# Four more blocks of a Chebyshev pass as plain 32-bit products, with turns of x1 among them

## The diff under test

PLAIN goes from 16 to 20, so units 48 to 59 are plain too and only units 60 to 71 are split. TensorE waits for the last cosine copy ahead of the plain products that follow the cosines (it waited behind them before). The five turns of x1 (tiles 0 to 4) move from units 51, 53, ... 59 to units 50, 52, ... 58, among plain products. The high and low parts of x1's tile 4 are no longer made. On ScalarE the copies of the turns and tile 5's high part now come ahead of the first high part of adj. On VectorE tile 5's three mixing steps and its variances stand in one row, without low parts of adj between them.

```diff
--- before.py
+++ after.py
@@ -50,7 +50,7 @@
 BANKS = 8
 TOP = 3
 GATHERS = 10
-PLAIN = 16
+PLAIN = 20
 IN_LOOP = 7
 AHEAD, BETWEEN = {7: 0, 11: 5, 15: 5}, {7: 4}
 POOL_MIXES = range(12, 20)
@@ -306,7 +306,7 @@
                 engine.wait_ge(adj_in[n % RAWS], 16 * (CHUNKS // RAWS * TILES + n // RAWS + 1))
 
         def x1_turn_unit(tau):
-            return FIRST_SPLIT + 3 + 2 * tau
+            return FIRST_SPLIT - 10 + 2 * tau
 
         def a_unit(tau):
 
@@ -478,7 +478,6 @@
                 for m in POOL_ROUNDS.get(j, ()):
                     mix_of(m)
             power_of(4)
-            x1_lo_of(4)
             power_of(5)
             x1_of(5)
             x1_lo_of(5)
@@ -752,14 +751,14 @@
                 if what == "a" and b == 0 and c == 11:
                     x1_cols_of(tau)
 
-            x1_hi_of(4)
+            x1_cols_of(0)
+            x1_cols_of(1)
+            x1_hi_of(5)
+            for tau in range(2, TILES - 1):
+                x1_cols_of(tau)
             for s in range(FIRST_SPLIT, UNITS):
                 high_unit(s)
-                if s == FIRST_SPLIT + 9:
-                    x1_hi_of(5)
                 for tau in range(TILES - 1):
-                    if s == x1_turn_unit(tau) + SPLITS - 1:
-                        x1_cols_of(tau)
                     if s == a_unit(tau) + SPLITS - 3:
                         a_stage_of(0, tau)
                     if s == a_unit(tau) + SPLITS - 1:
@@ -1106,11 +1105,19 @@
                     plain_product(p)
                 plain += BETWEEN.get(j, 1)
                 cosines(j, range(2, TILES))
+            def x1_to_columns(tau):
+
+                pe.wait_ge(x1_cols, CREDIT + tau)
+                turn(bank(7), plane_x[:, tau * TW:(tau + 1) * TW]).then_inc(x1_turned, 1)
+
+            pe.wait_ge(cos_kept, BLOCKS * TILES)
             for p in range(plain, CH * FIRST_SPLIT):
+                for tau in range(TILES - 1):
+                    if p == CH * x1_turn_unit(tau):
+                        x1_to_columns(tau)
                 plain_product(p)
 
 
-            pe.wait_ge(cos_kept, BLOCKS * TILES)
             pe.wait_ge(weights_mixed, 1)
 
 
@@ -1150,17 +1157,10 @@
                     x1_to_columns(tau)
                 adj_chunk(n_pass, t, c, *z)
 
-            def x1_to_columns(tau):
-
-                pe.wait_ge(x1_cols, CREDIT + tau)
-                turn(bank(7), plane_x[:, tau * TW:(tau + 1) * TW]).then_inc(x1_turned, 1)
-
             for s in range(FIRST_SPLIT, UNITS):
-                if s == FIRST_SPLIT or s == BY_BLOCK:
-                    pe.wait_ge(x1_lo, (1 if s == FIRST_SPLIT else 2))
+                if s == FIRST_SPLIT:
+                    pe.wait_ge(x1_lo, 1)
                 for tau in range(TILES - 1):
-                    if s == x1_turn_unit(tau):
-                        x1_to_columns(tau)
                     if s == a_unit(tau):
                         a_rows(0, tau)
                 split_unit(s)
@@ -1512,13 +1512,12 @@
 
             shares(TILES - 1)
             x1_of(4)
-            low_unit(FIRST_SPLIT)
             weights(TILES - 1)
             for k in range(TOP):
-                low_unit(FIRST_SPLIT + 1 + k)
                 mix_row(TILES - 1, k)
-            low_unit(FIRST_SPLIT + 4)
             x1_variances(5)
+            low_unit(FIRST_SPLIT)
+            low_unit(FIRST_SPLIT + 1)
 
 
             def a_cols_of(b, tau):
@@ -1575,7 +1574,7 @@
                     else:
                         result_sum(tau)
 
-            for s in range(FIRST_SPLIT + SPLITS + 1, UNITS):
+            for s in range(FIRST_SPLIT + 2, UNITS):
                 low_unit(s)
                 for tau in range(TILES - 1):
                     if s == a_unit(tau) + SPLITS - 3:
```

## What the kernel has to compute

```python
x = layernorm(x + L0(x, adj))   # this is x1
x = layernorm(x + L1(x, adj))

def L0(hidden, A):              # only its end matters here
    ...                         # y: correlation, gate, two attention layers
    cos = softmax(y @ y.T / (fl @ fl.T))
    top_v, top_i = top_k(cos, 3)
    return sum(softmax(top_v)[..., None] * y[top_i], axis=1)

def L1(x, L):                   # two convolutions of this form
    def cheb_conv(x, L, W, b):
        Tx0, Tx1 = x, L @ x
        out = Tx0 @ W[0] + Tx1 @ W[1]
        Tx2 = 2.0 * (L @ Tx1) - Tx0
        return out + Tx2 @ W[2] + b
    h = elu(cheb_conv(x, L, W0, b0))
    return elu(cheb_conv(h, L, W1, b1))
```

## Baseline

| what | value |
|---|---|
| median of 3 runs | 1284.4 us (1283.73 to 1285.46) |
| profiled execution | 1285.82 us, span 1284.1 us |
| TensorE (PE) busy | 1247.5 us, 97% |
| ScalarE (ACT), VectorE (DVE), GpSimd (POOL) busy | 822.0, 697.4, 168.1 us |
| chain that ended last | PE 88%, DVE 5%, DMA 2% |
| high part of 1024 columns of adj, ScalarE (L506) | 1058 ns each, 216 times |
| low part of them, VectorE (L1192) | 1237 ns each, 216 times |
| 895 to 921 us | PE busy 21.87 of 26.00 us, granted clock 0.93 |
| 921 to 1250 us | PE busy 328.95 of 329 us, granted clock 1.00 |

### One profiled run, no edit

One profiled execution on the slowest core, in us unless ns is written; L12 is line 12 of the kernel. 1 busy time (PEld: TensorE's weight loads), 2 busy tenths in 40 slices (PEclk: granted clock), 3 DMA queues, 4 the chain that ended last, 5 costly groups with the idle time before them and its releaser, 6 DMA issues.

```text
span 1284.1 us, 17611 instructions
## 1 busy us (share of the span) xinstructions
PE 1247.5 (97%) x6030; PEld 787.4 (61%) x6030; DVE 697.4 (54%) x805; ACT 822.0 (64%) x945; POOL 168.1 (13%) x190
## 2 busy tenths in 40 slices
PE   9999999999999999999998699999899999999995
PEld 8777744445454444444445455654787878888774
DVE  4887600000000001110116999997788989888996
ACT  4676655555555555656565777784677777777773
POOL 0211000000000000000001444575200000000332
PEclk9999999999999999999998899999999999999998
DMA  6988400000000100000004255558688899998992
GB/s 242 348 288 278 159 1 1 1 1 1 1 1 4 47 1 9 9 9 1 9 9 145 91 156 172 172 156 254 207 279 308 307 314 335 335 330 315 322 318 107
DMA packets 66167, 193.93 MB, mean 151 GB/s; under 512 B 7424, under 2 KB 11264, under 8 KB 65984
## 3 DMA queue, kind: packets, MB, share of 16 engines
q1 hardware_dynamic: 62112, 184.51, 41.9%
q0 software_dynamic: 2704, 6.03, 1.6%
q10 hardware_dynamic: 1296, 2.62, 0.6%
HBM read 189.99 MB, written 3.15 MB: 150 GB/s over the span
## 4 chain that ended last, share of the span: by engine, by line
PE 88%; DVE 5%; DMA 2%; POOL 1%; issue 1%; ACT 1%; POOLq 0%; DVEq 0%; SPq 0%; ACTq 0%
PE ps L947 20%; PE ps L940 17%; PE ps L798 9%; PE ps L796 9%; PE ps L797 9%; PE ps L809 6%; PE ps L1081 2%; PE ps L1083 2%; PE ps L1082 2%; DVE top_i L1451 1%; DVE top_v L1447 1%; PE ps L827 1%; DMA raw_front<-in_adj_t 1%; PE ps L956 1%; DMA raw_cheb<-in_adj_t 1%
## 5 line engine op out<-in xcount | busy, mean ns | idle before, releaser
L614 ACT ACTIVATE probs<-ps 128x1024 f32<-128x1024 f32 x288 | 271.5, 1031 | 150.1 <-PE ps L940 150.1
L1192 DVE TENSOR_TENSOR lo_cheb<-raw_cheb,hi_cheb 128x1024 fp32r<-128x1024 f32 x216 | 261.3, 1237 | 37.1 <-ACT hi_cheb L506 33.1
L506 ACT ACTIVATE hi_cheb<-raw_cheb 128x1024 fp32r<-128x1024 f32 x216 | 226.6, 1058 | 74.5 <-PE ps L798 57.6
L947 PE MATMUL ps<-probs,v_rows 128*64 128x512 f32 x1152 | 262.8, 598 | 0.0
L947 PEld LDWEIGHTS ps<-probs,v_rows 128*64 128x64 f32 x1152 | 76.3, 136 | 149.5 <-issue 124.4
L940 PE MATMUL ps<-q_hi,k_hi 64*128 64x512 f32 x576 | 122.9, 421 | 0.0
L796 PE MATMUL ps<-hi_cheb,a_hi 128*128 128x512 f32 x288 | 118.3, 411 | 0.0
L940 PE MATMUL ps<-q_hi,k_lo 64*128 64x512 f32 x576 | 114.4, 390 | 0.0
L940 PE MATMUL ps<-q_lo,k_hi 64*128 64x512 f32 x576 | 113.9, 390 | 0.0
L798 PE MATMUL ps<-hi_cheb,a_lo 128*128 128x512 f32 x288 | 112.7, 391 | 0.0
L797 PE MATMUL ps<-lo_cheb,a_hi 128*128 128x512 f32 x288 | 112.4, 390 | 0.0
(11 more groups left out here) (166 smaller groups left out, 1827.3 us busy)
## 6 DMA issues: line engine op xcount, KB each, us to landing
raw_cheb<-in_adj_t SPq DMA_DIRECT2D x264, 512.0 KB, 5.1
raw_front<-in_adj_t SPq DMA_DIRECT2D x72, 512.0 KB, 5.1
adj_kept<-in_adj_t SPq DMA_DIRECT2D x6, 512.0 KB, 10.5
x_rows_s<-in_x_rows SPq DMA_DIRECT2D x6, 256.0 KB, 4.5
plane_x<-in_x_cols SPq DMA_DIRECT2D x6, 256.0 KB, 6.0
plane_x<-in_x_rows ACTq DMA_DIRECT2D x1, 1536.0 KB, 6.4
y_scratch<-y_rows SPq DMA_DIRECT2D x6, 256.0 KB, 2.3
out_rows<-out_stage POOLq DMA_DIRECT2D x5, 256.0 KB, 4.5
```

The source lines that it names most:

```text
L506: return act.activation(dst, src, ACT.Copy)
L614: act.activation(probs[g % PROBS], ps[:, HEADS * s * TW:HEADS * (s + 1) * TW], ACT.Tanh).then_inc(tanh_done, 1)
L947: mm = pe.matmul(bank(6)[h * DH:(h + 1) * DH, :], v_rows[b][:, g * P + h * DH:g * P + (h + 1) * DH], probs[g % PROBS][:, h * TW:(h + 1) * TW],
L1192: return dve.tensor_tensor(out=dst, in0=a, in1=b.bitcast(F32), op=ALU.subtract)
```

## Measured

Change in run time: -0.19%.

| | before | after |
|---|---|---|
| median of 22 runs each, us | 1285.68 (1283.73 to 1287.32) | 1283.65 (1281.68 to 1285.21) |
| ratio after / before | | 0.9981, 95% interval 0.9975 to 0.9986 |
| profiled execution, span, us | 1285.82, 1284.1 | 1282.72, 1281.0 |
| VectorE, ScalarE busy, us | 697.4, 822.0 | 683.2, 809.5 |

The ratio stands for 2.4 us less (0.0019 x 1285.7; its interval for 1.8 to 3.2), the medians for 2.0.

The account below looks back on a forecast made before the run. TensorE was taken as the bound: 20.7 + 2.2 + 0.9 = 23.8 us in place of 26.2, a gain of 2.4 us, less 0.4 us at the seam, gave 1282.4 us, 8 times in 10 between 1281.0 and 1284.0.

Parts of the forecast that it names:

- The price of the plain products: Blocks 16 to 19: 24 plain products at 0.86 us each, against 1.37 us per two split ones, arithmetic 4 us dearer.
- What they bought: Blocks 16 to 19: plain products need neither high nor low parts, so every wait inside the 26.2 us should go.
- The wait for the cosine copy: Ahead of the plain products: their start moves from 873.72 to the copy's end at 874.52, some 0.9 us with the refill.
- The five turns: Turns of x1 among the plain products: they add about 0.45 us each, 2.2 us in all.
- The last tile's readiness: Tile 5's x1: mixing starts near 888, low part ends near 904, ready before TensorE asks at about 918.
- the loss at the seam: Block 20's first split units: low part at about 918.3, lead of four units gone, VectorE nearly full; 0.4 us off the gain.
- The slower way that the prediction named: Seam: waits of several tenths per unit or one long, then half-rate products; loses 2.4 us plus 1.5, 1285.9 us; slower 0.08.
- The time itself: Whole kernel: 1282.4 us, 8 times in 10 between 1281.0 and 1284.0.

## Afterwards

### Why the prediction was right, and where a step was off

The main cause of the measured outcome (ratio 0.9981, 2.4 us) is that TensorE was rid of 7.6 us of waits and half-rate work between the last cosine and unit 60, the first unit of block 20, and paid for it with 4.2 us of dearer arithmetic and a new wait of 0.85 us. "The stretch" below runs from the start of the last run of plain products, with any wait for the cosine copy just ahead of it, to the first turned A x1 behind unit 62. In the traces it fell from 50.98 to 48.48 us, 2.50 us.

- **The price of the plain products was right.** The prediction put it at 4 us. The 24 products of units 48 to 59 take 20.66 us plain (0.86 each) and 16.44 split (12 units of 1.37), 4.2 us more. The Trainium skill, in "FP8 and Floating Point Precision", section "TensorE Precision Notes", says that true FP32 takes four passes through the array. The trace agrees roughly: 0.86 us against 0.23 for one of the three faster matmuls is 3.7 times.
- **What they bought was right.** The prediction let every wait in these units go. Before, units 48 to 59 and five turns took 26.2 us, of which products and turns at full rate are 18.6 (12 x 1.37 and 5 x 0.43 to 0.44). The other 7.6 us were a stall of 2.9 us, in which a turn waited for ScalarE and ScalarE for the last tile's x1, about 1.6 us for the turn and products behind it at the 1.2 GHz level (granted clock 0.50), and some 3 us of waits for low parts. All three are gone after.
- **The wait for the cosine copy**, put at 0.9 us, was 0.85 us. With that wait moved behind 14 units of plain products, the kernel took 1282.46 us (ratio 0.9975), and the stretch was 0.97 us shorter.
- **The five turns**, put at 0.45 us each, cost 0.43. With them put back among split units the time was the same (ratio 0.9985), and so was the length from the start of the plain products to the fourth turned A x1 (58.59 against 58.57 us).
- **The last tile's readiness**, put at 904, was 905.02, with TensorE asking at 917.12. That it came so near is in part luck. From the inverse root to the low part's end the prediction carried over 9.9 us, and 10.2 were measured, but of other parts: GpSimd's two steps took 4.2 us instead of 7.9, and then the tile waited 4.0 us, because ScalarE copied the second turn before it made the high part. The slack is real: with the last tile's variance 6.9 us later in the changed kernel the time stayed (ratio 0.9981).
- **The step that was off is the loss at the seam**, where the split units begin. The prediction took 0.4 us off, because ScalarE and VectorE lost their lead there. The lead was lost, but nothing came of it: the first low part was ready at 916.98, 0.14 us ahead of need (a narrow margin), and TensorE was busy all of 917 to 960. The sum without that term was 2.4 us, and the stretch gave 2.50. The times alone cannot tell 2.0 us from 2.4: the medians give the one, the ratio the other. The slower way that the prediction named, a chain of small waits or a stall there with half-rate products behind it, did not show.
- **The time itself**, put at 1282.4 us, was 1283.65. The prediction started from a median of 1284.4 us of 3 runs; over 22 runs the kernel before took 1285.68, and these 1.3 us are the difference.

What no step of the prediction said is that the change is two remedies for one illness, and that the one it counted on is the costlier. With VectorE's three mixing steps of the last tile in one row alone, and twelve units left split, the kernel took 1279.93 us (ratio 0.9956): 5.7 us less than before, with one wait of 1.38 us left. The plain products with the last tile's variance nearly as late as in the kernel before (1.5 us earlier) give 2.4 us. Both together give 2.4 us too, since with plain products the early tile is worth nothing. On top of the row of mixing, the plain products and the cosine wait that came with them lose 3.2 us by the ratios and 3.4 by the stretches; 4.2 + 0.85 us for them, less the 1.5 us that unit 48 started late without them, make 3.6. With only ScalarE's order changed, so that the fourth turn no longer waits for the last tile, 3.10 us went from the stretch and 2.2 us (1.0 to 3.3) from the time.

Left open: the row of mixing both shortened the path to the last tile and took the mixing steps from between the low parts. Which of the two gave more of its 5.7 us was not separated.

### What to carry to other kernels

When the bound engine waits in a stretch, follow each wait back to its first cause before its work is made dearer to avoid it. Here the last tile came 9 us late through the order of VectorE's work. Reordering that alone was worth 5.7 us, where doing without the high and low parts of twelve units was worth 2.4. If one engine is full behind the place of a change, the gain in the stretch can be summed step by step and carried to the end; here 2.50 us in the stretch came out as 2.4 us by the ratio, with TensorE busy 324.95 of the 325 us from 921 to 1246 in the changed kernel.

### What the runs showed of the hardware

GpSimd's layernorm step of tile 5 (four instructions of 128 columns) took 3.13 us beside an idle VectorE in the changed kernel and 5.89 us in the kernel before, where low parts ran beside about three fifths of it. It took 7.57 us with the mixing in one row, where low parts ran beside most of it. First the row of the kernel before, then VectorE's low parts and GpSimd's step with the mixing in one row:

```profile
905.93 5.89 POOL L439 TENSOR_SCALAR plane_x<-plane_x,mean_var,inv_std 128x128 f32<-128x128 f32 x4
```

```profile
894.58 5.85 DVE L1192 TENSOR_TENSOR lo_cheb<-raw_cheb,hi_cheb 128x1024 fp32r<-128x1024 f32 x5
```

```profile
896.77 7.57 POOL L439 TENSOR_SCALAR plane_x<-plane_x,mean_var,inv_std 128x128 f32<-128x128 f32 x4
```

The small inverse root went from 1.00 us to 1.93 in the kernel before and 1.92 with the mixing in one row. The Trainium skill, in "SBUF — State Buffer", section "Who interferes with whom", says that a VectorE instruction with two inputs in SBUF contends with a GpSimd instruction that reads SBUF. The three runs agree: the low part is such an instruction, and GpSimd's step grew with the number of them beside it. That the shared access is the reason is the skill's statement; no run here separates it from other causes.

After an idle wait of 2.73 us the turn and the products behind it ran at a granted clock of 0.50 (914 to 917 in the kernel before, with TensorE busy 0.27 of the 3 us ahead of it). After one of 1.52 us, with ScalarE's order changed, the clock stayed at 1.00 (911 to 917, busy 4.48 of 6 us). The Trainium skill, in "TensorE: Matmul & The Clock Gate", section "What's actually happening", names 1.2 and 2.4 GHz as the only two states, set by how busy the engine has been; both readings fit it.
